# A two-layer macaron transformer on eight cores: five heads of the second attention get their bias through ScalarE and GpSimd, carriers go, and the order of work is new

## The chip, the cores and the metric

The kernel runs on all 8 cores of one Trainium2 chip. Each core takes 2 of the 16 sequences; nothing is exchanged between cores. The metric is device time in microseconds of the slowest core, and the question is how the changed kernel's time stands to the one of before.

## The reference, cut to what matters

Six residual stages, each on a layer norm of x, over 16 sequences of 256 tokens, width 128, in fp32:

```python
x = x + 0.5 * moe0(norm(x))    # 8 experts, top 2, squared relu, 128 -> 256 -> 128
x = x + attn0(norm(x))
x = x + 0.5 * moe0(norm(x))
x = x + 0.5 * moe1(norm(x))    # 8 experts, top 2, relu and biases, 128 -> 512 -> 128
x = x + attn1(norm(x))
x = x + 0.5 * moe1(norm(x))

# attn0: 16 heads, key width 4 + 4 (4 of them rotary), one null key and value per head
scores = concat([q @ k_null, q @ k.T])         # causal; the null key is always seen
out = (softmax(scores) @ concat([v_null, v])) @ wo
# attn1: 16 heads of width 8, a table of biases by head and distance
scores = q @ k.T / sqrt(8) + table[head, i - j + 127]     # causal
out = (softmax(scores) @ v) @ proj + proj_b
```

## The kernel before

The two sequences of a core are **streams** s0 and s1. A buffer name s_x in the profile stands for s0_x and s1_x. Each stream runs the six stages in turn; the streams overlap, so that one is in its feed-forward stage while the other is in attention.

**Order.** Nothing is scheduled by a tool. For each engine every stream is a Python generator that yields between steps, and `in_turn` pulls steps by a string of digits, TURNS: 0 and 1 are the streams, 2 and 3 preparation of weights and tables. So each engine's queue is written out by hand, and an engine runs its queue strictly in order: an instruction that waits for a semaphore holds all behind it.

**Feed-forward stages** (L217 to L453) carry fp32 as a high and a low part of fp32r: TensorE multiplies three products up (L228 to L230) and three down (L252, L253, L258); ScalarE rounds (L334) and squares or applies relu (L339); GpSimd and VectorE form the low parts (L357, L395).

**An attention stage**, for each of 16 heads, on 256 queries in two tiles of 128:
- TensorE writes first scores into PSUM (L535, L536). VectorE's `maxima` (L717) adds mask or bias and takes the row maximum with a custom instruction (L723), a 128x128 and a 128x256 part per head, each followed by a read of the accumulator; `place_maxima` (L727) does the following for 8 heads at once: L733 and L735 put minus the maximum, in a high and a low part, into a slot of q.
- TensorE transposes that q (L545), ScalarE copies it (L627), and TensorE writes second scores (L563, L564), keys by queries, from which the maximum is thus already subtracted. Five PSUM banks take them in turn (BANK).
- First layer: ScalarE takes the exponential straight from PSUM (L643) and GpSimd zeroes what lies above the diagonal (`keep`, affine_select, L664). Second layer: VectorE adds the bias (L787, L788) from PSUM into one of NB = 3 buffers `biased`, and ScalarE takes the exponential from there; the causal part lies in the bias table.
- TensorE multiplies by the values (L507), ScalarE copies sums in two halves (`copy_sums`, L594), TensorE turns them (L575), VectorE divides (L794 to L800), TensorE turns and projects (L580, L585) with ScalarE's copy between (L652), and VectorE adds to x (L805). Then the next norm follows: VectorE's statistics (L137, L141), GpSimd's variance step and its root (L160, L162), VectorE's normalisation (L148 or, ahead of the second layer's feed-forward, L152).
- The first layer's null key has its score from VectorE (L754, null_s). It is the start value of each maximum, and `null_d` (L779) is the null score less the maximum.

**Carriers** are copies of one column ahead of an instruction, so that the copy holds its wait: VectorE's ahead of each pair of heads of maxima (L720), GpSimd's ahead of each pair in `keep` (L661).

Of the kernel before, what the change touches and what calls it, by code (L numbers as in the profile page):

```python
# [21 lines left out]
P = 128  # L22
# [22 lines left out]
VALUES_LAG = 4  # L45
HC = T + P
KQ = 3 * HD

NPR, NJ, NB = 4, 4, 3
# [22 lines left out]
class Link:  # L72
# [5 lines left out]
    def __call__(self, instruction):  # L78
# [8 lines left out]
        "003300333333301301320033300100330002100022101011110111110110101110001010011000000001010000011111111111111111"  # L87
        "000000100001011000100010001001011100111011101011001010010010010000010000101011011001111001111100010110100101"
        "100011100101000000110000101011011001111111111000111110011110111110011000001000010100100101010001001001101101"
        "110111111101111111"),  # L90
    "scalar": (
        "022022020222000100100000030003301310111311111011101131101000010331111111000000000000000000100110111111111011"
        "111111001000010000100001000001101110111101111010111000100000010000000010000001000101110111111011100110001110"
        "111111111111110111100000000000100100011110100111111101111100100000100000001001000001010001010010111100111111"
        "1011111111111111"),
    "gpsimd": (
        "010002101210000021122111122000200020002211211211211100010011122001000000000110011000111111111111000010000000"
        "111011111111"),
    "tensor": (
        "000000000010020001000000010000000001010011011111111111110011111111111111101000100000010011100100001100011010"  # L100
        "001000011011000010110001110110101111110111110111001010100100000100000100100000010000001001000111111110101111"
        "110111010111000111011110001000000000000100010000000000001000000010010000010110001011011111111101111011111110"
        "111111100001111100110011111001111111110000110001000111001101000100010011011110011111111100011110111001111001"
        "110010010100100000001000000000010001000010000010010010010010100101010011001111011101110101110111111011111111"
# [112 lines left out]
def ffn_pe(nc, pe, s, g, f, n, c):  # L217
# [23 lines left out]
    def down(j):  # L241
        if n == j == 0 and s.number == STREAMS - 1:

            pe.wait_ge(g.curves_ready, 1)
# [246 lines left out]
def attn_pe(nc, pe, s, g, f, n, b):  # L491
    w, mm, tr = s.attn, nc.tensor.matmul, nc.tensor.transpose

    def values(j):

        if f.null:
            pe.wait_ge(s.p_ready, 2 * (j + 1))
        else:
            pe.wait_ge(s.p_raw, H * b + HPS * (j + 1))
# [671 lines left out]
```

## Time and profile before

| | us |
|---|---|
| median of 3 runs (309.0 to 311.05) | 309.08 |
| the profiled execution | 309.73 |
| its span, core 4, the slowest | 307.9 |
| spans of the cores, 0 to 7 | 304.6, 307.5, 304.6, 304.7, 307.9, 304.0, 304.9, 305.5 |
| busy: TensorE (matmul), VectorE, ScalarE, GpSimd | 266.5, 228.9, 192.7, 134.6 |
| the same as a share of the span | 87%, 74%, 63%, 44% |
| chain that ended last: TensorE, VectorE, ScalarE, issue | 64%, 18%, 9%, 5% |

The span is the time between the first and the last instruction on that core; the profiled execution is 1.83 us longer. Times in the rows below count from the span's start. The granted clock is TensorE's, as a share of 2.4 GHz: 0.50 is 1.2 GHz. The rows below are of the first attention (62 to 109 us) and the second (203 to 249 us).

### The profile page before, as it was taken

Reading aid. Unit: us, or ns where it says so; the run is one execution under the profiler, and the core shown is the slowest. Engines: PE = TensorE matmul, PEld = TensorE weight load, DVE = VectorE, ACT = ScalarE, POOL = GpSimd, SP = SyncE. Lnnn points to the kernel's source line nnn. Section 1 sums busy time; section 2 is a strip of 40 time slices with the busy share of each in tenths; the row PEclk is TensorE's granted clock in tenths of the full one; section 3 lists DMA queues with packets and bytes.
Section 4 is the critical chain, followed back from the end, with each engine's and each line's share of the span. In section 5 each row is a group of like instructions: output and inputs, shape, how many; then the busy total and the mean of one; then the engine's idle time right before and its main releaser. Section 6 shows DMA issues by size and latency. Waiting matters only on the chain.

```text
span 307.9 us, 5958 instructions; the slowest of 8 cores (304.0 to 307.9 us)
## 1 busy us (share of the span) xinstructions
PE 266.5 (87%) x1992; PEld 227.5 (74%) x1992; DVE 228.9 (74%) x824; ACT 192.7 (63%) x387; POOL 134.6 (44%) x182
## 2 busy tenths in 40 slices
PE   0599678876999999889999999969879798999995
PEld 0489667454756578779999999838566478989995
DVE  1898877489851359788997887967997848998672
ACT  1679697750755438688777777416537627767772
POOL 1024068660688804136665496331000105547753
PEclk9999799675555569999999999965556759999999
DMA  6999940000000000000299980000000000000000
GB/s 123 300 201 361 168 49 2 1 1 0 2 3 0 0 2 0 1 2 1 55 134 133 134 96 1 2 2 0 2 1 2 0 0 2 1 3 0 2 18 20
DMA packets 15712, 14.07 MB, mean 46 GB/s; under 512 B 1520, under 2 KB 13632, under 8 KB 15680
## 3 DMA queue, kind: packets, MB, share of 16 engines
q1 hardware_dynamic: 15680, 13.68, 24.6%
q8 instruction: 16, 0.26, 0.4%
q14 instruction: 16, 0.13, 0.2%
HBM read 12.36 MB, written 1.31 MB: 44 GB/s over the span
## 4 chain that ended last, share of the span: by engine, by line
PE 64%; DVE 18%; ACT 9%; issue 5%; DMA 1%; POOL 1%; SPq 0%; DVEq 0%; ACTq 0%; POOLq 0%
PE s_banks L228 7%; PE s_banks L258 6%; PE s_banks L252 6%; PE s_banks L230 6%; PE s_banks L229 6%; PE s_banks L507 6%; PE s_banks L253 6%; DVE s_junk L723 5%; PE s_banks L563 3%; PE s_banks L514 3%; PE s_banks L238 3%; PE s_banks L525 2%; ACT s_probs L643 2%; PE s_banks L169 2%; PE s_banks L575 2%
## 5 line engine op out<-in xcount | busy, mean ns | idle before, releaser
L357 POOL TENSOR_TENSOR s_h_lo<-s_h,s_h_hi 128x512 fp32r<-128x512 f32 x56 | 74.2, 1333 | 82.2 <-ACT s_h L339 78.1
L334 ACT ACTIVATE s_h_hi<-s_scaled 128x512 fp32r<-128x512 f32 x96 | 60.2, 632 | 22.9 <-DVE s_scaled L385 16.3
L385 DVE SCALAR_TENSOR_TENSOR s_scaled<-s_banks,b,s_wb 128x256 f32<-128x256 f32 x128 | 54.6, 477 | 12.9 <-PE s_banks L230 8.2
L228 PE MATMUL s_banks<-s_x_hi,ffn_up_hi 128*128 128x256 f32 x192 | 58.3, 304 | 3.0 <-DVE s_scaled L380 1.6
L229 PE MATMUL s_banks<-s_x_lo,ffn_up_hi 128*128 128x256 f32 x192 | 55.8, 291 | 0.0
L230 PE MATMUL s_banks<-s_x_hi,ffn_up_lo 128*128 128x256 f32 x192 | 55.7, 290 | 0.0
L252 PE MATMUL s_banks<-s_h_hi,ffn_down_hi 128*128 128x256 f32 x192 | 50.4, 285 | 0.0
L253 PE MATMUL s_banks<-s_h_hi,ffn_down_lo 128*128 128x256 f32 x192 | 49.7, 281 | 0.0
L339 ACT ACTIVATE s_h<-s_scaled 128x512 f32<-128x512 f32 x76 | 47.2, 621 | 0.0
L228 PEld LDWEIGHTS s_banks<-s_x_hi,ffn_up_hi 128*128 128x128 f32 x192 | 38.3, 200 | 5.7 <-DVE s_scaled L380 2.3
L258 PE MATMUL s_banks<-s_h_lo,ffn_down_hi 128*128 128x256 f32 x192 | 39.2, 288 | 0.9 <-DVE s_h_lo L395 0.9
L229 PEld LDWEIGHTS s_banks<-s_x_lo,ffn_up_hi 128*128 128x128 f32 x192 | 38.5, 201 | 0.1
L230 PEld LDWEIGHTS s_banks<-s_x_hi,ffn_up_lo 128*128 128x128 f32 x192 | 38.4, 200 | 0.0
L252 PEld LDWEIGHTS s_banks<-s_h_hi,ffn_down_hi 128*128 128x128 f32 x192 | 36.2, 189 | 0.3
L253 PEld LDWEIGHTS s_banks<-s_h_hi,ffn_down_lo 128*128 128x128 f32 x192 | 36.2, 188 | 0.0
L258 PEld LDWEIGHTS s_banks<-s_h_lo,ffn_down_hi 128*128 128x128 f32 x192 | 29.2, 189 | 1.6 <-DVE s_h_lo L395 1.2
L160 POOL TENSOR_TENSOR s_vare<-s_mv,first 128x2 f32<-128x2 f32 x12 | 2.6, 213 | 63.0 <-DVE s_mv L141 62.9
L380 DVE SCALAR_TENSOR_TENSOR s_scaled<-s_banks,s_wb 128x512 f32<-128x512 f32 x32 | 21.6, 686 | 6.2 <-PE s_banks L230 4.3
L563 PE MATMUL s_banks<-s_q2T,s_kT 26*128 26x256 f32 x64 | 21.7, 545 | 2.6 <-ACT s_oT L594 1.5
L305 ACT COPY s_wb<-s_banks 128x512 f32<-128x512 f32 x32 | 18.6, 580 | 7.9 <-PE s_banks L238 7.7
L507 PE MATMUL s_banks<-s_probs,s_v 128*32 128x256 f32 (+1 forms) x256 | 22.9, 508 | 0.0
L723 DVE CUSTOM_DVE_ANT_0 s_junk<-s_banks,mask,s_null_s 128x128 bf16<-128x128 f32 x64 | 22.8, 410 | 0.0
(157 smaller groups left out, 537.2 us busy)
## 6 DMA issues: line engine op xcount, KB each, us to landing
ffn_up_raw<-in_up SPq DMA_DIRECT2D x4, 512.0 KB, 10.7
ffn_down_raw<-in_down SPq DMA_DIRECT2D x4, 512.0 KB, 11.3
table_k<-curves_dram SPq DMA_DIRECT2D x16, 128.0 KB, 7.0
table_q<-curves_dram SPq DMA_DIRECT2D x16, 128.0 KB, 9.7
ffn_up_raw<-in_up SPq DMA_DIRECT2D x4, 256.0 KB, 7.2
ffn_down_raw<-in_down SPq DMA_DIRECT2D x4, 256.0 KB, 7.5
curves_dram<-s_curves SPq DMA_DIRECT2D x4, 256.0 KB, 8.7
wqkv<-in_wqkv SPq DMA_DIRECT2D x2, 192.0 KB, 4.0
```

What stands on the lines that cost most here:

```text
L228: mm(u, f.up_hi[:, k, :], m.x_hi[:, :], start=True, stop=False)
L229: mm(u, f.up_hi[:, k, :], m.x_lo[:, :], start=False, stop=False)
L230: last = mm(u, f.up_lo[:, k, :], m.x_hi[:, :], start=False, stop=True)
L252: mm(y, f.down_hi[:, k, :], h, start=k == 0, stop=False)
L253: mm(y, f.down_lo[:, k, :], h, start=False, stop=False)
L258: q = mm(y, f.down_hi[:, k, :], h, start=False, stop=last and i == 1 and f.b2 is None)
L334: nc.scalar.activation(m.h_hi[:, j % NH, :], m.scaled[:, j % NS, :], rounded).then_inc(s.hi_full, 1)
L339: nc.scalar.activation(m.h[:, j % NH, :], m.scaled[:, j % NS, :], rounded).then_inc(s.h_full, 1)
L357: nc.gpsimd.tensor_tensor(m.h_lo[:, j % NH, :], m.h[:, j % NH, :], m.h_hi[:, j % NH, :].bitcast(fp32), ALU.subtract).then_inc(s.lo_pool, 1)
L385: i = v.scalar_tensor_tensor(out=m.scaled[:, j % NS, k * T:(k + 1) * T], in0=s.ps[:, j % NU, k * T:(k + 1) * T], scalar=f.b1[:, 2 * j + k: ...
L507: i = mm(o, w.v[:, t, h, :], w.probs[:, h // 2 % NPR, h % 2, lo:hi], start=t == 0, stop=t == 1)
L723: i = v.tensor_tensor_reduce(out=w.junk[:, h % NJ, lo:hi], in0=s.ps[:, h % 4, lo:hi], in1=f.bias_q(h, t), scale=1.0, scalar=least, op0=ALU ...
```

## The change

- **Routed heads.** In the second layer the heads 2, 4, 7, 10 and 13 of each stream no longer get their bias from VectorE. ScalarE copies the scores from PSUM into `biased` (`copy_scores`), issued in front of the exponential two heads earlier; GpSimd adds the bias there in two instructions; the exponential waits for these. `biased` gets a fourth buffer.
- **No carriers.** Both copies of one column go; the wait stands on the instruction behind.
- **Null score.** The first layer's maxima start from a constant too, and one VectorE instruction per half (`v.tensor_tensor(..., ALU.max)` in `place_maxima`) takes in the null score. The wait for it moves from the first maxima to the first half's placement.
- **Semaphores** are merged, two and three into one, with the same events.
- **All four strings of TURNS** are new. VectorE's and ScalarE's first steps, the feed-forward stages and both attentions have other neighbours.

```diff
@@ tables
-NPR, NJ, NB = 4, 4, 3
+ROUTED = (2, 4, 7, 10, 13)
+ROUTE_LEAD = 2
+NPR, NJ, NB = 4, 4, 4
 TURNS = {
     "vector": (
-        "003300333333301301320033300100330002100022101011110111110110101110001010011000000001010000011111111111111111"
+        "003300333333333031120002030003130002310002100011111111111011001011000000110001000100000010111111111111111111"
...
+def routed(h):
+    return sum(x <= h for x in ROUTED)
+def bank_read(s, h):
+    return (s.for_pool, 1 + routed(h)) if h in ROUTED else (s.s2_biased, h + 1 - routed(h))
+def biased_ready(s, h):
+    return (s.from_pool, PAIRS + routed(h)) if h in ROUTED else (s.s2_biased, h + 1 - routed(h))
@@ attn_pe
-            pe.wait_ge(s.p_raw if f.null else s.s2_biased, earlier[-1])
+            pe.wait_ge(*(s.p_raw, earlier[-1]) if f.null else bank_read(s, earlier[-1] - 1))
@@ attn_act
+    def copy_scores(h):
+        act.wait_ge(s.s2_full, H * b + h + 1)
+        if h >= NB:
+            act.wait_ge(s.p_raw, H * b + h - NB + 1)
+        nc.scalar.copy(w.biased[:, h % NB, :], s.ps[:, BANK[h], 0:HC]).then_inc(s.for_pool, 1)
...
-            act.wait_ge(s.s2_biased, h + 1)
+            if h + ROUTE_LEAD in ROUTED:
+                copy_scores(h + ROUTE_LEAD)
+                yield
+            act.wait_ge(*biased_ready(s, h))
@@ attn_pool, keep
-        v.tensor_tensor(w.carrier[:, pair:pair + 1], g.eps[:, 0:1], g.eps[:, 0:1], ALU.mult)
@@ attn_pool, second layer
+        for h in ROUTED:
+            yield
+            if h == ROUTED[0]:
+                pool.wait_ge(g.load_tables, 16 * 4 * P // COPIES)
+            pool.wait_ge(s.for_pool, 1 + routed(h))
+            at = w.biased[:, h % NB, :]
+            v.tensor_tensor(at[:, 0:T], at[:, 0:T], f.bias_k(h, T), ALU.add)
+            v.tensor_tensor(at[:, T:HC], at[:, T:HC], f.bias_k(h, P), ALU.add).then_inc(s.from_pool, 1)
@@ attn_dve, maxima
-            v.tensor_copy(w.dve_carrier[:, h % 4:h % 4 + 1], g.eps[:, 0:1])
-            least = w.null_s[:, t * H + h:t * H + h + 1] if f.null else LEAST
-                                       scalar=least, op0=ALU.add, ...
+                                       scalar=LEAST, op0=ALU.add, ...
@@ attn_dve, place_maxima
+        if f.null:
+            if half == 0:
+                dve.wait_ge(s.null_score, 1)
+            nulls = w.null_s[:, :].rearrange("p (t h) -> p t h", h=H)[:, :, here]
+            v.tensor_tensor(w.top[:, :, here], w.top[:, :, here], nulls, ALU.max).then_inc(s.top_ready, 1)
+            dve.wait_ge(s.top_ready, half + 1)
@@ attn_dve, second layer's bias
         for h in range(H):
+            if h in ROUTED:
+                continue
```

Lines move with the edit: L723, L733 and L735 are L758, L774 and L776 after it, and L772 is the new maximum; L643 is L672, L594 is L614, L620 is `copy_scores`, L747 and L748 are GpSimd's adds, and L160 is L164.

VectorE's queue in the first attention. Before, two heads of stream 1 stand among the last of stream 0, each pair behind its carrier:

```order
L720 COPY s1_dve_carrier<-first 128x1
L723 ISA s1_junk,s1_top<-s1_banks,mask,s1_null_s 128x128
L723 ISA s1_top 128x1
L723 ISA s1_junk,s1_top<-s1_banks,mask,s1_null_s 128x256
L723 ISA s1_top 128x1
L720 COPY s0_dve_carrier<-first 128x1
L723 ISA s0_junk,s0_top<-s0_banks,mask,s0_null_s 128x128
```

Stream 0's second placement and what follows it, before:

```order
L733 TENSOR_SCALAR s0_q_stage<-s0_top 128x2x8
L735 SCALAR_TENSOR_TENSOR s0_q_stage<-s0_top,s0_q_stage 128x2x8
L779 TENSOR_TENSOR s0_null_d<-s0_null_s,s0_top 128x32
L720 COPY s1_dve_carrier<-first 128x1
L723 ISA s1_junk,s1_top<-s1_banks,mask,s1_null_s 128x128
```

The same place after:

```order
L758 ISA s0_junk,s0_top<-s0_banks,mask 128x256
L758 ISA s0_top 128x1
L772 TENSOR_TENSOR s0_top<-s0_top,s0_null_s 128x2x8
L774 TENSOR_SCALAR s0_q_stage<-s0_top 128x2x8
L776 SCALAR_TENSOR_TENSOR s0_q_stage<-s0_top,s0_q_stage 128x2x8
L758 ISA s1_junk,s1_top<-s1_banks,mask 128x128
L758 ISA s1_top 128x1
L758 ISA s1_junk,s1_top<-s1_banks,mask 128x256
L758 ISA s1_top 128x1
L821 TENSOR_TENSOR s0_null_d<-s0_null_s,s0_top 128x32
```

All 16 heads of stream 0 now stand ahead of all of stream 1, the null score is taken in by L772 in front of the placement, and null_d (L821) has moved behind the first head of stream 1.

ScalarE's queue in the second attention, around the two copies of stream 0's sums, before:

```order
L643 ACTIVATE s0_probs<-s0_biased_scores 128x384 x2
L594 COPY s0_oT<-s0_banks 128x512
L643 ACTIVATE s1_probs<-s1_biased_scores 128x384 x4
L643 ACTIVATE s0_probs<-s0_biased_scores 128x384
L643 ACTIVATE s1_probs<-s1_biased_scores 128x384
L643 ACTIVATE s0_probs<-s0_biased_scores 128x384
L594 COPY s0_oT<-s0_banks 128x512
L643 ACTIVATE s1_probs<-s1_biased_scores 128x384 x7
L652 COPY s0_xT<-s0_banks 128x256
L643 ACTIVATE s1_probs<-s1_biased_scores 128x384 x2
```

and after:

```order
L672 ACTIVATE s0_probs<-s0_biased_scores 128x384 x3
L614 COPY s0_oT<-s0_banks 128x512
L653 CAST s1_q2T<-s1_banks 128x512
L672 ACTIVATE s0_probs<-s0_biased_scores 128x384 x2
L653 CAST s1_q2T<-s1_banks 128x512
L614 COPY s0_oT<-s0_banks 128x512
L620 COPY s1_biased_scores<-s1_banks 128x384
L672 ACTIVATE s1_probs<-s1_biased_scores 128x384 x2
L620 COPY s1_biased_scores<-s1_banks 128x384
L672 ACTIVATE s1_probs<-s1_biased_scores 128x384 x3
L620 COPY s1_biased_scores<-s1_banks 128x384
L672 ACTIVATE s1_probs<-s1_biased_scores 128x384 x3
```

Five exponentials of stream 1 stood ahead of stream 0's second copy of sums, and none does now; a copy of scores stands two heads ahead of each routed exponential.

GpSimd's queue at the end of the second attention, before:

```order
L683 TENSOR_TENSOR s1_x<-s1_x,bo 128x256
L484 TENSOR_TENSOR s1_k_stage<-s1_qkv,s1_k_stage 128x32x8
L160 TENSOR_TENSOR s0_vare<-s0_mv,first 128x2
L162 TENSOR_TENSOR s0_rstd<-s0_vare,first 128x2
L357 TENSOR_TENSOR s0_h_lo<-s0_h,s0_h_hi 128x512 x3
```

and after:

```order
L747 TENSOR_TENSOR s1_biased_scores<-s1_biased_scores,table_k 128x256
L748 TENSOR_TENSOR s1_biased_scores<-s1_biased_scores,table_k 128x128
L164 TENSOR_TENSOR s0_vare<-s0_mv,first 128x2
L166 TENSOR_TENSOR s0_rstd<-s0_vare,first 128x2
L361 TENSOR_TENSOR s0_h_lo<-s0_h,s0_h_hi 128x512 x2
```

The adds of five routed heads of each stream (20 instructions; the last head's two are shown) have come between stream 1's k_stage and stream 0's variance step.

## Rows read from the trace of the kernel before

**Rows 1.** Six stretches of core 4: windows; busy us (instructions) of each engine, TensorE's clock, DMA share.
```profile
62.00:77.00 15.00, 10.13 (x59) 7.49 (x56) 14.35 (x85) 4.36 (x11) 5.36 (x6) 0.61 0.00 1
77.00:89.00 12.00, 11.35 (x95) 7.97 (x97) 10.71 (x65) 7.96 (x19) 9.29 (x24) 0.50 0.01 2
89.00:109.00 20.00, 19.17 (x148) 11.75 (x144) 4.21 (x17) 10.41 (x26) 15.61 (x35) 0.50 0.00 1
212.00:230.00 18.00, 15.46 (x102) 11.43 (x104) 17.11 (x103) 7.38 (x16) 0.00 (x0) 0.50 0.01 1
230.00:237.00 7.00, 6.82 (x71) 4.44 (x72) 5.96 (x22) 4.84 (x12) 0.00 (x0) 0.55 0.01 2
237.00:249.00 12.00, 9.26 (x80) 5.82 (x84) 8.25 (x32) 7.01 (x16) 0.90 (x2) 0.76 0.00 0
```

**Rows 2.** TensorE's waits, first attention, 62 to 109 us: us in total, times, longest.
```profile
PE s_banks L535 <- DVE s_top L723: 2.3, 4, 1.1
PE s_banks L545 <- DVE s_q_stage L735: 1.7, 1, 1.7
```

**Rows 3.** TensorE's waits, second attention, 203 to 249 us.
```profile
PE s_banks L545 <- DVE s_q_stage L735: 1.3, 1, 1.3
```

**Rows 4.** VectorE's timeline, first attention: start, duration, instruction, idle before.
```profile
76.10 0.18 DVE L733 TENSOR_SCALAR s_q_stage<-s_top 128x16 fp32r<-128x16 f32 x1
76.31 0.19 DVE L735 SCALAR_TENSOR_TENSOR s_q_stage<-s_top,s_q_stage 128x16 fp32r<-128x16 f32 x1
...
76.52 0.14 DVE L720 COPY s_dve_carrier<-first 128x1 f32<-128x1 f32 x1
76.58 0.34 DVE L723 CUSTOM_DVE_ANT_0 s_junk<-s_banks,mask,s_null_s 128x128 bf16<-128x128 f32 x1
...
77.93 0.15 DVE L720 COPY s_dve_carrier<-first 128x1 f32<-128x1 f32 x1
```

**Rows 5.** VectorE's timeline, second attention.
```profile
226.03 0.15 DVE L720 COPY s_dve_carrier<-first 128x1 f32<-128x1 f32 x1
...
227.20 0.15 DVE L720 COPY s_dve_carrier<-first 128x1 f32<-128x1 f32 x1
...
228.81 0.42 DVE L787 TENSOR_TENSOR s_biased_scores<-s_banks,table_k 128x256 f32<-128x256 f32 x1
...
229.34 0.41 DVE L787 TENSOR_TENSOR s_biased_scores<-s_banks,table_k 128x256 f32<-128x256 f32 x1
...
234.22 0.28 DVE L788 TENSOR_TENSOR s_biased_scores<-s_banks,table_k 128x128 f32<-128x128 f32 x1
```

**Rows 6.** VectorE's timeline on core 4, from stream 1's last placement to stream 0's output.
```profile
88.42 0.42 DVE L733 TENSOR_SCALAR s_q_stage<-s_top 128x16 fp32r<-128x16 f32 x1
...
103.63 0.42 DVE L805 TENSOR_TENSOR s_x<-s_banks,s_x 128x256 f32<-128x256 f32 x1 [5.78 <-PE s_banks L585]
```

**Rows 7.** Groups by shape: the first layer's exponentials, and two adds of GpSimd's.
```profile
L643 ACT ACTIVATE s_probs<-s_banks 128x384 f32<-128x384 f32 x32 | 14.1, 491 | 8.2 <-PE s_banks L564 8.1
...
L683 POOL TENSOR_TENSOR s_x<-s_x,bo 128x256 f32<-128x256 f32 x2 | 1.5, 739 | 0.0
...
L689 POOL TENSOR_TENSOR s_turned<-s_qkv,sin 128x128 f32<-128x128 f32 x2 | 1.3, 646 | 1.9 <-ACT s_qkv L603 1.9
```

**Rows 8.** ScalarE's timeline, second attention.
```profile
231.66 1.81 ACT L643 ACTIVATE s_probs<-s_biased_scores 128x384 f32<-128x384 f32 x4
...
241.61 0.35 ACT L652 COPY s_xT<-s_banks 128x256 f32<-128x256 f32 x1
```

**Rows 9.** GpSimd's timeline, second attention.
```profile
244.15 0.20 POOL L160 TENSOR_TENSOR s_vare<-s_mv,first 128x2 f32<-128x2 f32 x1 [35.06 <-DVE s_mv L141]
```

**Rows 10.** Window of 90 to 100 us on core 6.
```profile
90.00:100.00 10.00, 8.40 (x89) 5.21 (x87) 2.01 (x4) 6.59 (x16) 9.33 (x19) 0.84 0.01 2
```

**Rows 11.** The same two instructions on core 6.
```profile
87.68 0.42 DVE L733 TENSOR_SCALAR s_q_stage<-s_top 128x16 fp32r<-128x16 f32 x1
...
101.19 0.42 DVE L805 TENSOR_TENSOR s_x<-s_banks,s_x 128x256 f32<-128x256 f32 x1 [4.81 <-PE s_banks L585]
```

More of the change, by code:

```diff
@@ L500, in values @@
         if j == SETS // 2:
-            pe.wait_ge(s.p_raw if f.null else s.s2_biased, max(h for h in range(H) if BANK[h] == 1) + 1)
+            last = max(h for h in range(H) if BANK[h] == 1)
+            pe.wait_ge(*(s.p_raw, last + 1) if f.null else bank_read(s, last))
         for t, (lo, hi) in enumerate(((0, T), (T, HC))):
@@ L711, in attn_pool @@
                                 ALU.mult)
+    else:
+        for h in ROUTED:
[6 more added lines that the diff above has]
+            v.tensor_tensor(at[:, T:HC], at[:, T:HC], f.bias_k(h, P), ALU.add).then_inc(s.from_pool, 1)
 def attn_dve(nc, dve, s, g, f, n, b):
@@ L769, in attn_dve @@
         if h == 0:
-            dve.wait_ge(*(s.null_score, 1) if f.null else (g.load_tables, 16 * 4 * P // COPIES))
+            if not f.null:
+                dve.wait_ge(g.load_tables, 16 * 4 * P // COPIES)
         maxima(h)
@@ L845, in program @@
                   pick=sb("pick", [WR, E], fp32r), lower=view["lower"],
-                  neg_half=view["neg_half"], eps=view["eps"], load_tables=load_tables, curves_ready=curves_ready, curves_stored=curves_stored)
+                  neg_half=view["neg_half"], eps=view["eps"], load_tables=load_tables, curve_step=curve_step, curves_stored=curves_stored)
         def split_matrices(name, blocks, stack):
@@ L934, in stream @@
             w.biased = fb("biased_scores", [P, NB, HC])
-            w.carrier, w.dve_carrier = fb("carrier", [P, PAIRS]), fb("dve_carrier", [P, 4])
             w.att, w.aT = norm.xn, norm.xT
@@ L1028, in prepare @@
                 dve.wait_ge(load_later, LATER)
-                v.tensor_reduce(distance[:, :], rel[:, :].rearrange("p (h d) -> p h d", d=HD), AX.X, ALU.add).then_inc(distance_sum, 1)
+                v.tensor_reduce(distance[:, :], rel[:, :].rearrange("p (h d) -> p h d", d=HD), AX.X, ALU.add).then_inc(curve_step, 1)
                 yield
-                dve.wait_ge(curve_psum, 1)
+                dve.wait_ge(curve_step, 2)
                 near, far = far_bank[0:H, 0:P], far_bank[0:H, P:2 * P]
@@ L1089, in prepare @@
                 pe.wait_ge(load_later, LATER)
[L1090 removed]
+                pe.wait_ge(curve_step, 1)
                 nc.tensor.matmul(far_bank[0:H, 0:P], distance[:, :], g.ident[:, :], start=True, stop=True)
[L1092 removed]
+                nc.tensor.matmul(far_bank[0:H, P:2 * P], distance[:, :], flip[:, :], start=True, stop=True).then_inc(curve_step, 1)
             pe.wait_ge(load_const, 16)
```

56 lines of the change are left out of this document (27 added, 29 removed).

## The prediction

> **What bounds the kernel now.** I started with the page's busy shares and its chain of waits, which the table ahead gives: TensorE is busy for 87% of the span and makes up 64% of the chain that ended last, VectorE 18%, ScalarE 9%. The busy shares say that TensorE sets the pace on average; what a change in the attention stages is worth has to be read from those stages. So the next view is the table of windows, in six stretches [rows 1]. The reader is to see the two stretches in which TensorE is short of work. From 62 to 77 us, the maxima of the first attention, TensorE works 10.13 of 15 us while VectorE works 14.35. From 212 to 230 us, the same point of the second attention, it works 15.46 of 18 and VectorE 17.11. In both, VectorE is the limit. The stretches behind them are different: 77 to 89 has TensorE at 11.35 of 12 us, 89 to 109 at 19.17 of 20, and 230 to 237 at 6.82 of 7, although the granted clock there is 0.50 to 0.55, that is 1.2 GHz for nearly all of it; 237 to 249 has 2.74 us idle again.
>
> The list of TensorE's waits names who is late. In the first attention these are the maxima (L723, before which the next score tile can't be overwritten, 2.3 us) and the placement of the maxima in q (L735, 1.7 us in one wait) [rows 2]; in the second, the placement again (1.3 us) [rows 3]. All of it is VectorE's work, which is the work that the change shortens. A gain can thus come from the idle time of these stretches and from nowhere else: 4.87 + 0.65 + 0.83 = 6.35 us in the first attention, 2.54 + 0.18 + 2.74 = 5.46 us in the second.
>
> **Part A, the first attention.** VectorE's timeline shows a pair of heads as the step from one carrier copy to the next, 76.52 to 77.93: 1.41 us. Of it the carrier takes 0.06 (76.52 to 76.58; its 0.14 us of busy time overlap the next instruction) [rows 4]. In the second layer, where the maxima start from a constant, as all do after the change, the same pair takes 226.03 to 227.20, 1.17 us with its carrier [rows 5], so 1.10 to 1.11 without it. A pair thus gets 0.31 us cheaper. The new step that takes in the null score once per half is a small operation between others; the nearest row is the placement L733, which gives way to L735 after 0.21 us (76.10 to 76.31) [rows 4]. Its upper bound is the 0.42 us that the same L733 took at 88.42 [rows 6], in a stretch in which GpSimd was busy for 9.29 of 12 us [rows 1]. I take 0.21, since the two steps of stream 0 stand early.
>
> Until stream 0's second placement (76.10) the saving is 8 pairs x 0.31 = 2.48, plus one pair's time, 1.41, because the two heads of stream 1 that stood among stream 0's now stand behind, minus 2 x 0.21 = 0.42: 3.47 us. For stream 1's last placement it is 16 x 0.31 - 4 x 0.21 = 4.1 us. What follows a placement is TensorE's second scores, and from there on TensorE was nearly full, so I take the first of the two: **-3.5 us**. The bounds are 0 (TensorE has other work to do just then and the time comes back as queueing behind it) and -4.9 (all its idle time between 62 and 77 us). Moving the null score's wait from the first maxima to the placement can only take a wait away; it is inside this term.
>
> **Part B, the second attention.** A head's bias costs VectorE 0.53 us (228.81 to 229.34) [rows 5]. Five heads of each stream leave it. Ahead of stream 0's last bias add (234.22) also stood the adds of five heads of stream 1, which the new order puts behind. So 10 x 0.53 + 8 carriers x 0.07 = 5.9 us of VectorE's work go from in front of that instruction. TensorE can't use all of it: the idle time of 212 to 230 is 2.54 us, and of the 2.74 us in 237 to 249 I give half, since part of them is the tail of stream 0's own output chain. That makes **-3.9 us**; the bounds are -2.5 (the first stretch alone) and -5.5 (all idle time of the three).
>
> What it costs: per routed head ScalarE makes one more pass over 128x384 from PSUM, 0.49 us by the exponentials of the first layer, which have that shape and source; GpSimd makes a 128x256 and a 128x128 add, by its nearest rows 0.74 + 0.65 = 1.39 us [rows 7]. Ten copies are 4.9 us on ScalarE, which has 37 - 19.23 = 17.8 us free from 212 to 249, and 13.9 us on GpSimd, which is idle there [rows 1]. The copy is issued two heads ahead of its use, so it lies beside other work as long as two exponentials and what ScalarE waits for cover the adds; I cost it at nothing, and the third rival holds what it costs if that cover is gone.
>
> One wait is new and isn't covered. GpSimd's queue runs in order, and stream 1's five routed heads now stand ahead of stream 0's variance step (L160) for the last stage; behind that wait the reciprocal root, VectorE's normalisation L152 and, with it, the last feed-forward stage of stream 0. Before, that step ran at 244.15 [rows 9], 2.54 us after ScalarE's copy of the transposed output began (L652, 241.61) [rows 8]. After, ScalarE still has from there: that copy 0.35, the copy of head 10 at 0.49, the adds of head 10 at 1.39, an exponential at 0.45 (four in a row take 1.81) [rows 8], the copy of head 13 at 0.49, and its adds at 1.39: 4.56 us. The variance step comes 2.0 us later. TensorE has stream 1's values to work on meanwhile, so this costs between 0 and 2.0; since the 237 to 249 stretch had 2.74 us idle even without it, I take all: **+2.0 us**. B is -1.9.
>
> **Part C, what I cost at nothing.** GpSimd's 16 carriers stand beside affine_select in a stretch with 15.61 of 20 us busy on GpSimd and TensorE full [rows 1]; a fourth buffer of biased scores can only free waits; the merged semaphores count the same events. If a wait placed on the custom instruction itself costs as much as the carrier did, A and B lose 8 x 0.06 and 8 x 0.07, about 1 us together. Start and feed-forward stages are written out in another order while the edit itself adds and removes nothing there: 0, within +-1.5 us.
>
> **Sum.** The profiled execution took 309.73 us, of which 307.9 are the span. -3.5 - 3.9 + 2.0 = -5.4 gives 304.3. That execution is 0.65 above the median of 309.08, so the forecast is **303.7 us**. About 1% is what a measurement of this kernel tells from no change.
>
> **Rivals.** First, *TensorE takes it back*. Three of the six stretches have it at about 95% or more at 1.2 GHz [rows 1]. If stream 0's second scores, started earlier, only queue with stream 1's first scores, what is gained in the first attention is the idle time of the two full stretches, 0.65 + 0.83 = 1.5, and in the second the 2.5 of its first stretch, less the new wait of 2.0: -2.0, so 307.1 us. For it speaks that 89 to 109 is full, against it the 4.87 idle us ahead of 77.
>
> Second, *the faster clock comes back in the attention stages*. On core 6 the granted clock from 90 to 100 us was 0.84 and TensorE needed 8.40 us of ten [rows 10], where core 4 had 0.50 and 19.17 of 20 [rows 1]. From stream 1's last placement to stream 0's output, core 4 took 88.42 to 103.63, 15.21 us [rows 6], and core 6 87.68 to 101.19, 13.51 [rows 11]: 1.7 us. If closing the gaps does this on the slowest core in both attentions, another 3.4 us go: 300.3. Against it stands core 4's own row: 19.17 of 20 us busy and the clock stays at 0.50, which in this trace was the level after the stretch with gaps. The Trainium skill, "TensorE: Matmul & The Clock Gate", Part 1, says that the throttled state is the default and activity releases it; by that rule a fuller attention would end here, and core 4's row of 89 to 109 doesn't agree while core 6's does.
>
> Third, and slower, *the detour over three engines is exposed*. A routed head needs copy, adds and two handovers ahead of its exponential: 0.49 + 1.39 = 1.88 us, against two exponentials, 0.90, that stand between. If nothing else covers it, each of the ten heads holds ScalarE, and with it the values and the next use of the buffer, for 1.0 us: +9.8. With nothing gained in B and -3.5 from A the profile gives 316.0, the median 315.4. It decides from 0.66 us uncovered per head, (3.5 + 3.1) / 10, on. For it speaks that 0.90 is less than 1.88, against it that ScalarE is busy for only 12.22 of the 25 us from 212 to 237 [rows 1], so that it waits for others there already.
>
> **How the numbers follow.** The forecast gets 0.53 with a range of its own from 300.9 to 305.9 (A from -4.9 to -2, B from -3.5 to -0.5, not all at one end). TensorE taking it back gets 0.25, the clock 0.12, the exposed detour 0.10. The range has to take in the first two rivals to hold 8 in 10: its low end lies 1.3 below the second's 300.3 for the start's and the feed-forward's share, its high end is the first rival's 307.1 with 1.5 for an A of nothing and 0.7 for waits that cost what the carriers did: 299.0 to 309.3. Faster by over 1%, below 306.0: the forecast, the clock and a few of the first rival's cases, 0.68. Slower by over 1%, above 312.2: most of the third, 0.09. The rest, 0.23, is within 1%.
>
> **What the profile after would show.** A is right if a pair of maxima takes 1.10 us, stream 0's second placement comes some 3.5 us earlier counted from the same start, and TensorE's idle time between the first maxima and 77 us falls by that. B is right if the waits of TensorE for VectorE's placement and bias shrink, GpSimd's adds take about 1.39 us a head, and ScalarE doesn't idle for GpSimd. The new wait shows as stream 0's variance step in the second attention some 4.6 us behind its output copy. The forecast is wrong if TensorE's idle time only changes its name, if GpSimd's adds turn up as the releaser of ScalarE or TensorE, or if the granted clock of the attention stages differs from 0.50.

## The result, and the profile after

| | before | after |
|---|---|---|
| median on the same chip, 4 runs each | 309.5 (309.0 to 311.05) | 301.54 (301.19 to 302.19) |
| the profiled execution | 309.73 | 301.66 |
| its span | 307.9 | 299.9 (core 3) |

The ratio is 0.9754 [0.9718, 0.9791], 2.5% faster, or 7.6 us by the medians' ratio. The forecast was 303.7 us within 299.0 to 309.3. The page after, busy times and the chain of waits: TensorE's share of the chain has risen from 64% to 69%, VectorE's has fallen from 18% to 13%.

```profile
PE 262.2 (87%) x1992; PEld 223.4 (75%) x1992; DVE 219.9 (73%) x776; ACT 194.6 (65%) x397; POOL 145.7 (49%) x186
...
PE 69%; DVE 13%; ACT 8%; issue 3%; POOL 3%; DMA 2%; SPq 0%; DVEq 0%; POOLq 0%; ACTq 0%
```

**Where the time came from.** VectorE adds to x twelve times per core, once per stage and stream, and these adds cut a trace into parts that any two kernels share. The *middle* is here from stream 1's add after the first feed-forward stage to its add after the third, so it holds the first attention and two feed-forward stages; before it lies the *start*, behind it the *end* with the second attention and the last feed-forward stage. These two adds bound the middle, on core 3 after.

```profile
53.57 0.42 DVE L457 SCALAR_TENSOR_TENSOR s_x<-s_banks,s_x 128x256 f32<-128x256 f32 x1 [0.27 <-PE s_banks L297]
...
194.58 0.42 DVE L457 SCALAR_TENSOR_TENSOR s_x<-s_banks,s_x 128x256 f32<-128x256 f32 x1
```

As medians over the eight cores, the start went from 53.84 to 52.33 us (-1.5), the middle from 146.06 to 140.75 (-5.3), the end from 103.21 to 102.77 (-0.4). These add up to -7.2. The six stretches that answer to [rows 1], on core 3:

```profile
61.00:75.00 14.00, 10.77 (x71) 8.68 (x68) 12.97 (x82) 7.88 (x19) 3.23 (x6) 0.60 0.01 2
75.00:87.00 12.00, 10.96 (x106) 7.25 (x107) 8.46 (x49) 6.71 (x15) 11.77 (x20) 0.50 0.00 1
87.00:105.00 18.00, 17.11 (x134) 11.16 (x134) 7.00 (x22) 9.72 (x25) 15.43 (x26) 0.50 0.00 1
206.00:224.00 18.00, 17.23 (x136) 11.77 (x136) 16.65 (x94) 11.71 (x26) 5.70 (x10) 0.50 0.00 1
224.00:231.00 7.00, 6.79 (x54) 4.52 (x46) 3.17 (x11) 5.79 (x13) 3.42 (x6) 0.50 0.01 4
231.00:243.00 12.00, 9.45 (x76) 5.88 (x72) 6.99 (x30) 6.12 (x14) 3.17 (x6) 0.50 0.00 1
```

The reader is to see three things. In the maxima of the first attention TensorE's idle time fell from 4.87 to 3.23 us. In those of the second it fell from 2.54 to 0.77. And the clock in the last stretch is 0.50, where it was 0.76. One thing these rows of a single core hide: on core 3 the clock stays at 0.50 from 87 to 105 us, but cores 0, 1, 2 and 6 were granted 2.4 GHz there for 6.8 us, where before only cores 2 and 6 were. On core 0:

```profile
90.00:97.00 7.00, 5.36 (x61) 3.47 (x60) 2.91 (x9) 4.62 (x11) 6.92 (x15) 0.99 0.00 0
```

Over the whole middle (medians over the cores, which need not add up; 1034 matmuls in both kernels) TensorE's idle time fell by only 1.3 us, from 12.1 to 10.8. Its busy time fell by 4.4, from 133.9 to 129.5, and the time at 1.2 GHz by 6.8, from 51.2 to 44.4. So most of what the middle gained is not idle time. Of TensorE's waits in the first attention, the placement's one, 1.7 us in [rows 2], is 0.8:

```profile
PE s_banks L555 <- DVE s_top L758: 1.6, 2, 0.9
...
PE s_banks L565 <- DVE s_q_stage L776: 0.8, 1, 0.8
```

In the second attention the placement's wait of [rows 3] is gone (the same transposition still waits 0.8 us for the maxima, 0.7 before), and a wait for ScalarE's copy of the sums is the longest; the bias makes 0.2 us:

```profile
PE s_banks L583 <- ACT s_oT L614: 1.7, 1, 1.7
...
PE s_banks L583 <- DVE s_biased_scores L832: 0.2, 1, 0.2
```

VectorE's timeline that answers to [rows 4]: a pair is the step from 65.52 to 66.63, 1.11 us, as forecast, and the new null step L772 takes 0.17 to 0.82 us.

```profile
65.52 0.28 DVE L758 CUSTOM_DVE_ANT_0 s_junk<-s_banks,mask 128x128 bf16<-128x128 f32 x1
...
66.63 0.28 DVE L758 CUSTOM_DVE_ANT_0 s_junk<-s_banks,mask 128x128 bf16<-128x128 f32 x1
...
71.14 0.17 DVE L772 TENSOR_TENSOR s_top<-s_top,s_null_s 128x16 f32<-128x16 f32 x1
...
84.14 0.82 DVE L772 TENSOR_TENSOR s_top<-s_top,s_null_s 128x16 f32<-128x16 f32 x1
```

The detour by shape (to [rows 7]): the adds cost 0.73 + 0.46 = 1.18 us a head on GpSimd instead of 1.39, the copy 0.47.

```profile
L747 POOL TENSOR_TENSOR s_biased_scores<-s_biased_scores,table_k 128x256 f32<-128x256 f32 x10 | 7.3, 727 | 21.0 <-ACT s_biased_scores L620 21.0
L620 ACT COPY s_biased_scores<-s_banks 128x384 f32<-128x384 f32 x10 | 4.7, 473 | 1.6 <-PE s_banks L584 1.6
L748 POOL TENSOR_TENSOR s_biased_scores<-s_biased_scores,table_k 128x128 f32<-128x128 f32 x10 | 4.6, 457 | 0.0
```

ScalarE waited for GpSimd's adds seven times, 2.3 us in all, where before it waited 8.7 us in nine waits for VectorE's:

```profile
ACT s_probs L672 <- POOL s_biased_scores L748: 2.3, 7, 0.4
```

The new wait, stream 0's variance step (to [rows 8, 9]), on GpSimd:

```profile
234.67 0.45 POOL L748 TENSOR_TENSOR s_biased_scores<-s_biased_scores,table_k 128x128 f32<-128x128 f32 x1
235.92 0.19 POOL L164 TENSOR_TENSOR s_vare<-s_mv,first 128x2 f32<-128x2 f32 x1 [0.80 <-DVE s_mv L145]
```

It came 5.36 us after ScalarE's output copy (L681, 230.56), near the 4.56 forecast, but it didn't wait for GpSimd's queue. The last add had ended at 235.12, and the step idled 0.80 us for VectorE's mean and variance. These were late because x itself came at 234.54, when TensorE's projection ended that stands behind stream 1's values.

### The profile page after: what moved, and what is told of

Read it like the earlier page. It is cut to its first block, busy times and chain, and to the rows that moved or that the text cites. A ratio compares the mean times of both kernels' runs of the same rounds, so it can differ in the third digit from the quotient of the medians.

```text
span 299.9 us, 5922 instructions; the slowest of 8 cores (296.3 to 299.9 us)
## 1 busy us (share of the span) xinstructions
PE 262.2 (87%) x1992; PEld 223.4 (75%) x1992; DVE 219.9 (73%) x776; ACT 194.6 (65%) x397; POOL 145.7 (49%) x186
## 4 chain that ended last, share of the span: by engine, by line
PE 69%; DVE 13%; ACT 8%; issue 3%; POOL 3%; DMA 2%; SPq 0%; DVEq 0%; POOLq 0%; ACTq 0%
PE s_banks L527 8%; PE s_banks L232 7%; PE s_banks L262 6%; PE s_banks L234 6%; PE s_banks L233 6%; PE s_banks L256 6%; PE s_banks L257 6%; PE s_banks L583 4%; DMA ffn_up_raw<-in_up 2%; PE s_banks L534 2%; PE s_banks L242 2%; PE s_banks L555 2%; PE s_banks L556 2%; DVE s_junk L758 2%; PE s_banks L271 2%
## 5 line engine op out<-in xcount | busy, mean ns | idle before, releaser
L361 POOL TENSOR_TENSOR s_h_lo<-s_h,s_h_hi 128x512 fp32r<-128x512 f32 x56 | 75.9, 1369 | 81.2 <-ACT s_h L343 75.6
L233 PE MATMUL s_banks<-s_x_lo,ffn_up_hi 128*128 128x256 f32 x192 | 55.2, 287 | 0.0
L232 PEld LDWEIGHTS s_banks<-s_x_hi,ffn_up_hi 128*128 128x128 f32 x192 | 37.7, 196 | 5.3 <-DVE s_scaled L384 3.0
L233 PEld LDWEIGHTS s_banks<-s_x_lo,ffn_up_hi 128*128 128x128 f32 x192 | 37.9, 197 | 0.1
L234 PEld LDWEIGHTS s_banks<-s_x_hi,ffn_up_lo 128*128 128x128 f32 x192 | 37.6, 196 | 0.0
L527 PE MATMUL s_banks<-s_probs,s_v 128*32 128x256 f32 (+1 forms) x256 | 23.9, 528 | 0.1
L758 DVE CUSTOM_DVE_ANT_0 s_junk<-s_banks,mask 128x128 bf16<-128x128 f32 x64 | 18.6, 353 | 6.0 <-PE s_banks L556 6.0
L583 PE MATMUL s_banks<-s_q2T,s_kT 26*128 26x256 f32 x64 | 19.9, 560 | 3.2 <-ACT s_oT L614 2.7
L402 DVE SCALAR_TENSOR_TENSOR s_h_lo<-s_scaled,s_h_hi 128x512 fp32r<-128x512 f32 x20 | 18.7, 939 | 1.8 <-ACT s_h_hi L338 1.7
```

Source lines behind the costliest of these rows:

```text
L232: mm(u, f.up_hi[:, k, :], m.x_hi[:, :], start=True, stop=False)
L233: mm(u, f.up_hi[:, k, :], m.x_lo[:, :], start=False, stop=False)
L234: last = mm(u, f.up_lo[:, k, :], m.x_hi[:, :], start=False, stop=True)
L361: nc.gpsimd.tensor_tensor(m.h_lo[:, j % NH, :], m.h[:, j % NH, :], m.h_hi[:, j % NH, :].bitcast(fp32), ALU.subtract).then_inc(s.lo_pool, 1)
L527: i = mm(o, w.v[:, t, h, :], w.probs[:, h // 2 % NPR, h % 2, lo:hi], start=t == 0, stop=t == 1)
L583: mm(o[:, 0:T], w.kT[rows, j, 0:P], w.q2T[rows, j, 0:T], start=True, stop=True)
```

## The experiments

Every kernel starts from the changed one. The columns give the ratio to the kernel before with its 95% interval (the changed kernel's is 0.9754 [0.9718, 0.9791]), then the middle and the end as above, and "stalled": per core, the time by which VectorE's instructions between 50 and 150 us exceeded the shortest of the same line and shape on that core, summed; median over cores. It is a sum over rows of the timelines; rows that merge several instructions are left out.

| kernel | ratio | middle | end | stalled |
|---|---|---|---|---|
| before | 1 | 146.06 | 103.21 | 4.2 |
| after | 0.9754 | 140.75 | 102.77 | 3.6 |
| order_only | 1.0252 [1.0218, 1.0286] | 146.06 | 112.07 | 8.7 |
| no_route | 1.0019 [0.9995, 1.0043] | 140.72 | 111.36 | 3.5 |
| dear_maxima | 0.9967 [0.9936, 0.9999] | 146.01 | 102.96 | 10.7 |
| old_order_cheap | 0.9958 [0.9931, 0.9985] | 144.89 | 103.24 | 4.0 |
| gpsimd_carriers | 0.9841 [0.9795, 0.9888] | 143.01 | 102.41 | 6.3 |
| vector_carriers | 0.9750 [0.9712, 0.9787] | 140.19 | 102.09 | 3.5 |
| null_start | 0.9740 [0.9706, 0.9773] | 139.89 | 102.75 | 2.8 |
| vector_dear | 0.9765 [0.9735, 0.9795] | 141.54 | 102.95 | 2.8 |
| new_first_old_second | 0.9750 [0.9713, 0.9787] | 140.53 | 103.76 | 3.8 |
| second_routed_old_order | 0.9850 [0.9806, 0.9894] | 141.15 | 103.76 | 3.7 |
| splits_later | 0.9947 [0.9919, 0.9975] | 147.44 | 102.58 | 8.2 |
| splits_after_ffn | 0.9949 [0.9920, 0.9979] | 145.95 | 100.49 | 7.2 |

**Order or instructions?** Four kernels split the change into its new order, its routing and its cheaper first attention. `order_only` has the new order with the old instructions, without the null step L772 (the add of a head that was routed stands just ahead of the next one's):

```diff
-ROUTED = (2, 4, 7, 10, 13)
+ROUTED = ()
+        v.tensor_tensor(w.carrier[:, pair:pair + 1], g.eps[:, 0:1], g.eps[:, 0:1], ALU.mult)
+            v.tensor_copy(w.dve_carrier[:, h % 4:h % 4 + 1], g.eps[:, 0:1])
-                                       scalar=LEAST, op0=ALU.add, ...
+                                       scalar=w.null_s[:, ...] if f.null else LEAST, op0=ALU.add, ...
```

> The new order of work with the instructions of before: carriers and the null score as start value are back, no head is routed (VectorE adds the bias of a formerly routed head just ahead of the next head's). Theory 1 (the gain is the shorter work of VectorE, as the prediction's sum has it): about 309, no gain. Theory 2 (the gain is made in the first layer, by the cheaper maxima together with the order that fits them): 306 to 308, the start's 1.5 and little else. Rival (the order alone makes the gain): 302 to 303.

`no_route` has only the first of these lines, `dear_maxima` all but the first:

> The changed kernel without routed heads: cheaper maxima and new order stay, VectorE adds all 16 biases again, the formerly routed one just ahead of the next head's. Theory 1 (the second attention brings what the prediction gave it): 1.9 us slower than the changed kernel, about 303.5. Theory 2 (routing shortens the second attention, but what it gains is paid back behind it): 301 to 302.5. Rival (routing carries the gain): 305 or more.

> The changed kernel with both carriers back and the null score as the start value of each maximum again; routing and order stay. Theory 1: the prediction's term of the first attention is lost, +3.5, about 305. Theory 2: more than that, 305.5 to 307.5, since a later first attention is also cold for longer. Rival (the order alone): 302.

`old_order_cheap` has the changed code, unrouted, with the four TURNS strings of before:

```diff
-ROUTED = (2, 4, 7, 10, 13)
+ROUTED = ()
-        "003300333333333031120002030003130002310002100011111111111011001011000000110001000100000010111111111111111111"
+        "003300333333301301320033300100330002100022101011110111110110101110001010011000000001010000011111111111111111"
```

> The order of work of before with no carriers and the null score taken in once per half; no head is routed. Theory 1: the cheaper maxima without the two heads of stream 1 moved, about 2 us less than before, 307. Theory 2: 305 to 307. Rival (the order alone makes the gain): 309, as before.

Cheaper instructions in the old order give 0.4%, the new order with the old instructions is 2.5% slower, and in the middle the order alone gives nothing (146.06 both times), the instructions alone 1.2 us, both 5.3: neither is worth much without the other. In the end part the new order without routing costs 8.6 us (111.36 against 102.77): it leaves room for work that VectorE no longer does, and is a loss if VectorE still does it. Of the times expected, only that of `old_order_cheap` came near (some 308 us, against 305 to 307). `order_only` (some 317 us by its ratio) and `dear_maxima` (some 308) lie above all that was expected of them. `no_route` (some 310) lies where the rival had it, but routing doesn't carry the gain, as the end part below shows.

**Which instructions?** Each piece of the old first attention was put back alone: GpSimd's carrier, VectorE's, the null start, and the last two together (`vector_dear`).

```diff
+        v.tensor_tensor(w.carrier[:, pair:pair + 1], g.eps[:, 0:1], g.eps[:, 0:1], ALU.mult)
```

> The changed kernel with GpSimd's 16 carriers back, nothing else. Theory 3 (in the new order GpSimd, busy for all of 86 to 94 us, sets the end of the first attention, so that the carriers costed at nothing carry most of what the dear maxima lost, 6 to 7 us): 304 to 306. Theory 1 (VectorE's pairs make the gain, GpSimd's carriers are covered): 301 to 302.

```diff
+            v.tensor_copy(w.dve_carrier[:, h % 4:h % 4 + 1], g.eps[:, 0:1])
```

> The changed kernel with VectorE's 32 carriers back, nothing else. Theory 1: 8 to 16 pairs x 0.06 us ahead of each placement, 0.5 to 1 us slower than the changed kernel, 302 to 302.5. Theory 3: the same as the changed kernel, 301.5 to 302, since GpSimd is later.

```diff
-                                       scalar=LEAST, op0=ALU.add, ...
+                                       scalar=w.null_s[:, ...] if f.null else LEAST, op0=ALU.add, ...
```

> The changed kernel with the null score as start value of each maximum again and no step for it in the placement; no carriers, routing and order stay. Theory 1: a pair costs 0.25 us more and the placement 0.2 less, 2 to 3 us slower than the changed kernel, about 304. Theory 3: 302 to 303, since GpSimd is later.

> The changed kernel with all that made VectorE's maxima dear before, carriers and the null score as start value together; GpSimd's carriers stay away. Each alone cost nothing, and with GpSimd's carriers as well 6 to 7 us were lost. Theory 3 (GpSimd's queue sets the first attention): 301.5 to 302.5. Theory 4 (VectorE has slack for one of the two, not for both): 303 to 305. Theory 1: 304 or more, and then the single runs are not understood.

The three edits on VectorE are within the changed kernel's interval, alone and together. GpSimd's carrier alone costs 0.9%, 2.7 us; from five executions, and the two intervals only just don't overlap. `dear_maxima` and `vector_dear` differ in that one line, and by 2.0%, 6 us. Both place stream 0's second maxima at the same point, 18.50 and 18.51 us after the middle's beginning (after 18.04, before 22.06). So it isn't VectorE's maxima that come late. One execution of `gpsimd_carriers`, the profiled one, had a core that ran 1137 us; it is left out, and the rows are of its other cores. VectorE there, core 4:

```profile
89.89 3.50 DVE L845 TENSOR_TENSOR s_xn<-s_num,s_rden 128x256 f32<-128x256 f32 x1
```

and GpSimd on the same core, one instruction behind the other:

```profile
89.87 0.78 POOL L693 TENSOR_SCALAR_AFFINE_SELECT s_probs<-s_probs 128x256 f32<-128x256 f32 x2
90.60 1.28 POOL L1020 TENSOR_TENSOR ffn_down_lo<-ffn_down_raw,ffn_down_hi 128x512 fp32r<-128x512 f32 x1
91.83 1.28 POOL L1018 TENSOR_TENSOR ffn_up_lo<-ffn_up_raw,ffn_up_hi 128x512 fp32r<-128x512 f32 x1
93.05 0.39 POOL L690 TENSOR_TENSOR s_carrier<-first 128x1 f32<-128x1 f32 x1
```

The division of stream 0's output, whose operands both lie in SBUF, takes 3.50 us and ends as the carrier of 93.05 does. In the changed kernel it took 0.52 on core 3:

```profile
92.09 0.52 DVE L844 TENSOR_TENSOR s_xn<-s_num,s_rden 128x256 f32<-128x256 f32 x1
```

In `dear_maxima`, core 3, two steps are caught, and TensorE waits 3.9 us for the second. The multiply a few steps ahead of it, which reads PSUM and SBUF, keeps its 0.42:

```profile
84.49 3.41 DVE L816 TENSOR_TENSOR s_null_d<-s_null_s,s_top 128x32 f32<-128x32 f32 x1
90.70 0.42 DVE L833 TENSOR_TENSOR s_num<-s_banks,s_nulls 128x256 f32<-128x256 f32 x1 [2.79 <-PE s_banks L595]
...
91.65 4.91 DVE L839 TENSOR_TENSOR s_xn<-s_num,s_rden 128x256 f32<-128x256 f32 x1
```

```profile
PE s_banks L600 <- DVE s_xn L839: 3.9, 1, 3.9
```

The division is held on all eight cores of `dear_maxima`, for 3.6 to 4.9 us, and TensorE waits 2.3 to 3.9 us for it. In `gpsimd_carriers` it is held on five of the seven cores, for 2.5 to 3.5 us. On the other two, 3 and 6, an earlier step is caught instead, stream 1's last placement, and TensorE waits for that. On core 3:

```profile
83.51 0.83 DVE L775 TENSOR_SCALAR s_q_stage<-s_top 128x16 fp32r<-128x16 f32 x1
84.38 3.29 DVE L777 SCALAR_TENSOR_TENSOR s_q_stage<-s_top,s_q_stage 128x16 fp32r<-128x16 f32 x1
```

```profile
PE s_banks L565 <- DVE s_q_stage L777: 3.3, 1, 3.3
```

The Trainium skill, "SBUF — State Buffer", section "Who interferes with whom", says that VectorE and GpSimd share a pair of ports under an exclusive lock: a VectorE instruction with two SBUF inputs contends with a GpSimd instruction that reads SBUF, one with at most one SBUF input doesn't unless it runs in one of VectorE's 2-port modes. The rows agree for two inputs (0.42 for the step from PSUM, 4.91 for the one from SBUF), and here the wait lasted over several GpSimd instructions in a row. Steps with one SBUF input and an output in SBUF were stretched too, L775 above to 0.83 us from 0.18; in which mode they ran is not shown.

**Does GpSimd's work do it without carriers?** Five weight splits, 1.27 us each, were moved in GpSimd's string alone, twice: behind stream 1's last affine_select, and some 17 us further, into the feed-forward stage.

```diff
-        "001000211100000212211111002002022000022121221121111012010001112000100000100101100001011111111111000001111100"
+        "001000211100000212211111002002022000021111111101222222010001112000100000100101100001011111111111000001111100"
```

> The changed kernel with five of GpSimd's weight splits for the second layer (1.27 us each) moved from between stream 1's affine_selects of the first attention to behind the last of them, where GpSimd idles for about 9 us. Theory 3: stream 1's values come up to 6 us earlier at GpSimd, TensorE can use the 2 to 3.5 us that it idles in 78 to 102: 299 to 301. If GpSimd is not the limit there: 301.5.

```diff
+        "001000211100000212211111002002022000022111111110101002222201112000100000100101100001011111111111000001111100"
```

> As the kernel with GpSimd's weight splits moved, but to another place: five of them stand behind stream 0's second low part of the second feed-forward stage, some 15 us later, where GpSimd waited from about 115 to 123 us. Theory 5 (it was the neighbourhood that cost 6 us: VectorE's small steps with two operands in SBUF, L427 to L436, took 0.9 to 1.4 us each beside GpSimd's splits instead of 0.2 to 0.3): these steps take 0.2 to 0.3 again, and the time is 299.5 to 301.5, with the affine_selects not late. If GpSimd's late splits rather hold the last feed-forward stage of the first pair: 303 or more. If the same loss turns up beside other two-operand steps of VectorE: 302 to 304.

Both lose 2%, most of the change's gain. On core 0 of `splits_later` the small steps of stream 0's top-2 choice stretch from 0.2 or 0.3 us to the pitch of the splits:

```profile
100.55 1.20 DVE L430 TENSOR_TENSOR s_glog<-s_glog,s_rstd 128x16 f32<-128x16 f32 x1
101.68 1.43 DVE L434 TENSOR_TENSOR s_ahead<-s_biased 128x128 f32<-128x128 f32 x1
103.14 1.23 DVE L435 TENSOR_TENSOR s_ahead<-s_biased 128x128 f32<-128x128 f32 x1
```

```profile
100.45 1.28 POOL L1016 TENSOR_TENSOR ffn_down_lo<-ffn_down_raw,ffn_down_hi 128x512 fp32r<-128x512 f32 x1
101.67 1.29 POOL L1018 TENSOR_TENSOR ffn_down_lo<-ffn_down_raw,ffn_down_hi 128x512 fp32r<-128x512 f32 x1
102.90 1.32 POOL L1016 TENSOR_TENSOR ffn_up_lo<-ffn_up_raw,ffn_up_hi 128x512 fp32r<-128x512 f32 x1
```

```profile
PE s_banks L279 <- DVE s_wparts L447: 4.4, 1, 4.4
```

The changed kernel, same core and lines:

```profile
99.22 0.18 DVE L430 TENSOR_TENSOR s_glog<-s_glog,s_rstd 128x16 f32<-128x16 f32 x1
99.31 0.29 DVE L434 TENSOR_TENSOR s_ahead<-s_biased 128x128 f32<-128x128 f32 x1
99.63 0.29 DVE L435 TENSOR_TENSOR s_ahead<-s_biased 128x128 f32<-128x128 f32 x1
```

In `splits_after_ffn` stream 0's chain is free and stream 1's is caught instead, 19 us later on core 0, and TensorE waits for its end:

```profile
119.47 1.19 DVE L430 TENSOR_TENSOR s_glog<-s_glog,s_rstd 128x16 f32<-128x16 f32 x1
120.58 1.41 DVE L434 TENSOR_TENSOR s_ahead<-s_biased 128x128 f32<-128x128 f32 x1
```

```profile
PE s_banks L279 <- DVE s_wparts L447: 5.0, 1, 5.0
```

Neither time is what was hoped for. Theory 3, GpSimd's own queue as the limit, expected 299 to 301 us of `splits_later`, which took some 307 by its ratio. `splits_after_ffn`, with about as much, lies where late splits had been expected to hold the feed-forward stage (303 or more). That isn't the reason: on no core of either kernel does TensorE wait for one of GpSimd's splits. For `s_wparts`, which ends VectorE's chain of small steps, it waits on every core, 4.0 to 4.6 us in one and 5.0 in the other, against 0.2 in the changed kernel.

So a run of GpSimd instructions without gaps holds up those steps of VectorE that fall into it and have their operands in SBUF. In the table the stalled time rises by 4.6 and 3.6 us while the middle gets 6.7 and 5.2 longer; for `gpsimd_carriers` it is 2.7 and 2.3, for `dear_maxima` 7.1 and 5.3. The two agree in size and not us by us: some stalls lie off the chain, and part of the rest is not accounted for.

**The end part.** `new_first_old_second` has the new order up to the end of stream 1's second feed-forward stage and from there the old one, unrouted; `second_routed_old_order` is the same with five heads routed:

```diff
-ROUTED = (2, 4, 7, 10, 13)
+ROUTED = ()
-        "000000100111000000100010001001011100111011101000110011001010100010010111000101010110001010111110001011010011"
+        "000000100111000000100010001001011100111011101000111010010010010000010000101011011001111001111100010110100101"
```

> The new order up to the end of stream 1's second feed-forward stage, with cheaper maxima; from there the order of before, and no routed heads. It tells what the second half of the change, routing with the order made for it, is worth against the best known second half without it. By the parts of the traces (start and first layer as in the changed kernel, 103.2 us instead of 102.8 from stream 1's last feed-forward stage of the first pair on, and up to 0.9 for the stage between): 301.5 to 303. Were routing worth the 1.9 us of the prediction: 303.5. Were it worth the 8 us that leaving it out of the new order cost: 309.

> As the kernel with the new order up to stream 1's second feed-forward stage and the order of before from there, now with the five heads routed in that order of before: the copy stands ahead of the exponential two heads earlier, VectorE's adds of these heads are taken out and all else stands as it did; GpSimd's adds stand behind stream 1's k_stage, stream 0's first. It tells routing from the order made for it. Theory 1 (VectorE's relief is worth what the prediction gave it, before the new wait): 298 to 300. Theory 2 (what routing frees is not used, since the clock and the queues behind take it): 301 to 302.5. Rival 3 of the prediction (the detour is exposed): 303 or more.

The old order of the rest is as fast as the new one (0.9750 against 0.9754): routing and its order together are worth nothing that these runs can measure. Routing in the old order costs 1%, by the slowest core; the median end is the same, 103.76. With some 304 us by its ratio it lies where the exposed detour was expected (303 or more), but the detour is covered: ScalarE waits for GpSimd's adds for 1.2 or 1.3 us per core. There its cores fall in two groups: 0, 2 and 5 took 106.3 us for the end, the others 103.7 or 103.8. Core 0, from 195 us on:

```profile
195.00:255.00 60.00, 50.02 (x350) 35.78 (x349) 38.55 (x181) 32.91 (x74) 17.93 (x33) 0.60 0.01 1
230.00:240.00 10.00, 8.53 (x54) 5.97 (x54) 3.99 (x13) 6.64 (x15) 3.41 (x6) 0.50 0.00 1
```

and core 1, which runs the same program 4 us earlier:

```profile
191.00:251.00 60.00, 49.09 (x372) 36.15 (x371) 40.88 (x190) 34.55 (x76) 20.27 (x36) 0.69 0.00 1
225.00:235.00 10.00, 7.41 (x74) 4.68 (x64) 5.27 (x19) 7.13 (x17) 4.32 (x8) 0.81 0.01 2
```

The cores differ in one stretch, 0.50 against 0.81. `splits_after_ffn` shows the same: its end part has the changed kernel's instructions and order, six of its cores spent 37.5 us of it at 1.2 GHz (counted as below) and took 100.5, the other two 47.8 and took 102.7. That bears on the change. I counted per core the time at 1.2 GHz in the end part (each 1 us window counts 2 minus twice its granted clock): 38.4 us in the mean of 24 cores of three kernels with its old order, and 45.4 in 39 cores of five kernels with the new one (the changed kernel, `vector_carriers`, `null_start`, `gpsimd_carriers`, `dear_maxima`), whose end is shorter by 0.66 us in these means (103.25 and 102.59). Along the cores of one order, a microsecond more at 1.2 GHz goes with 0.17 us more time; with all eight kernels of the new order it is 0.20. So 7.0 us more of it would take back some 1.2 us, and at equal clock the new order would be about 1.9 us shorter, by this estimate. This is a correlation along cores; no run set the clock by itself.

## Why the prediction was right, and where it failed

The time came out 2.2 us below the forecast and inside the range. In part that is luck: no term has both its size and its reason right, and the sizes that were missed partly cancel. The terms came out as follows.

- **What bounds the kernel: half held.** TensorE was short of work in the maxima of both attentions, and its idle time fell there. But the step "a gain can thus come from the idle time of these stretches and from nowhere else" failed: in the middle idle time gives 1.3 us, and TensorE's busy time, for the same matmuls, 4.4. It goes with 6.8 us less at 1.2 GHz; how much of it the clock makes, no run shows.
- **Part A: the time was there, the mechanism wasn't.** A pair costs 1.11 us and stream 0's second placement comes 4.0 us earlier (3.5 forecast). But the step "a pair thus gets 0.31 us cheaper", times eight, is not what moved it: with the dear pairs the placement still comes 3.5 us earlier (18.51 against 22.06), and `vector_dear` is as fast. In the old order the cheap pairs bring the placement only 0.9 us forward (21.16). The new order did it, and not only by stream 1's heads behind stream 0's, the 1.41 of the forecast: stream 0's first placement, ahead of which none of stream 1's heads stood, already comes 2.5 us earlier (11.34 against 13.84), with dear pairs as well (11.33). That 4.0 is near 3.5 is luck.
- **Part C: the step that failed.** GpSimd's carriers were costed at nothing, because TensorE was full beside them. With them the changed kernel loses 2.7 of its 7.6 us, and 6 where VectorE has its old instructions. They cost this in the new order: before, the division took 0.42 us on six cores and 1.14 on two, and in the old order all the cheaper instructions together bring 0.4%. The forecast looked at who waits for GpSimd's queue and not at whom GpSimd's run of instructions holds up on VectorE. [Rows 6] had the sign of it, a placement step at 0.42 instead of 0.18 beside a busy GpSimd; I took it for an upper bound of a small step only.
- **Part B: too large.** Forecast -1.9, measured -0.4 by the parts, and nothing by the ratio of `new_first_old_second`. The relief came: in the second attention TensorE's idle time, median over cores, fell from 9.68 to 7.59 us. What was not in the sum is the clock, which is at 1.2 GHz for longer; the prediction had named a clock other than 0.50 as a way to be wrong, but only as a gain. That this took back the rest is the correlation above, not an experiment. The **new wait** of +2.0 had the right place and time (5.36 us against 4.56) but another cause: x was late, not GpSimd's queue.
- **The start**, 0 within 1.5, gave -1.5. It goes with the new order: `old_order_cheap` starts with 54.3 us, and every kernel that has the new order there with 51.6 to 53.1, cheap instructions or dear. Which part of the order does it was not tested.
- **Rivals.** *TensorE takes it back* happened in part: of the 8.0 us by which stream 0's first attention ended earlier, counted from the middle's beginning (49.36 to 41.33), 5.3 are left at the middle's end. *The faster clock* came in part: core 3 has 0.50 from 87 to 105 us, but four cores instead of two had 2.4 GHz for 6.8 us there, and the second attention has more time at 1.2 GHz, not less. *The exposed detour* didn't come: 2.3 us of waits for ten heads instead of 9.8.

What in the new order of the middle makes the 5.3 us was not taken apart. Nor is it settled how long a VectorE step stays held when GpSimd's instructions follow each other: the division slipped in after one in the changed kernel and waited for several with the carriers. No kernel here beats the changed one by more than its interval; the lowest ratio is 0.9740 [0.9706, 0.9773], without the null step.

## What to carry to other kernels

Cost an instruction on GpSimd by what VectorE does beside it, not by its own duration: look for VectorE steps with their operands in SBUF, those with two above all, that take longer in a stretch where GpSimd has no gaps, and keep such runs away from the chain that the next stage waits for. Test a new order and the cheaper instructions apart and together, since each alone may show nothing or a loss. And where TensorE is at 1.2 GHz, read the granted clock again after the change before counting idle time as gained.

## What was not expected of the hardware

- A VectorE division with both operands in SBUF took 4.91 us instead of 0.42 beside GpSimd instructions that followed each other without a gap; small steps went from 0.18 to 1.20 and from 0.29 to 1.43. Maxima and multiplies with one operand in PSUM kept their time (0.28 to 0.29 us for a 128x128 maximum, 0.42 for the multiply).
- A carrier of 0.2 us, 16 times on GpSimd, cost the kernel 2.7 to 6 us, while steps of VectorE were held up for 2.5 to 4.9 us beside it.
- Cores that run the same program a few microseconds apart were granted different clocks for the same stretch, 0.50 and 0.81, and the last part took them 106.3 and 103.7 us.
